# One span of edge rows per batch of four node tiles, and a transposing pass for x, in a two-layer graph kernel

### Which function is being tuned?

```python
def _L0_gnn_ref(h, mask, src, dst, W):
    msgs = h[src] * mask[:, None]
    neigh = jax.ops.segment_sum(msgs, dst, num_segments=h.shape[0])
    out = (1.0 + EPS) * h + neigh
    return out @ W.T
...
x = _layernorm(x + _L0_gnn_ref(x, edge_weight, src, dst, L0_gnn_W), axis=-1)
x = _layernorm(x + _L1_gnn_ref(x, edge_index, edge_type_5, ...), axis=-1)
```

### What does the change do?

The four windows of a batch become one span of 336 rows: two blocks of 128 rows and one of 80. Block 0 is compared with tiles 0 to 2, block 1 with tiles 0 to 3, block 2 with tile 3, so three one-hots of 384, 512 and 128 columns replace four of 128. The matmuls have the same widths. Two loads replace four, and the subtraction of the batch's first node becomes two instructions. The products of x with the identity are marked `is_transpose`. The setup tests, for the new limits, whether the edges fit. The second node stage keeps its windows.

```diff
+LAST_ROWS = 80
+SPAN = 2 * P + LAST_ROWS
+BLOCKS = [(P, 0, 3), (P, 1, BT), (LAST_ROWS, 3, BT)]
+HOTS = [sum(hi - lo for _, lo, hi in BLOCKS[:k]) * P for k in range(len(BLOCKS) + 1)]
...
+def load_span(sp, a, win, win_in, used, start, i, o):
+    sp.wait_ge(used, done(i * TB + o - WSLOTS))
+    sp.nop(nofuse=True)
+    w = o % WSLOTS
+    sp.dma_start(win[:, w, 0:2, :], a[bass.ds(start, 2 * P), :].rearrange("(k p) f -> p k f", p=P)).then_inc(win_in[w], 16)
+    sp.dma_start(win[0:LAST_ROWS, w, 2, :], a[2 * P:, :][bass.ds(start, LAST_ROWS), :]).then_inc(win_in[w], 16)
...
-        nc.vector.tensor_scalar(rel[:, u, :], win[:, w, :, F], m.batch_0[:, bass.ds(b, 1)], None,
-                                ALU.subtract).then_inc(rel_ok, 1)
+        nc.vector.tensor_scalar(rel[:, u, 0:2], win[:, w, 0:2, F], m.batch_0[:, bass.ds(b, 1)], None, ALU.subtract)
+        nc.vector.tensor_scalar(rel[0:LAST_ROWS, u, 2:3], win[0:LAST_ROWS, w, 2, F:F + 1],
+                                m.batch_0[0:LAST_ROWS, bass.ds(b, 1)], None, ALU.subtract).then_inc(rel_ok, 1)
...
-        for n in range(BT):
...
-                last = nc.vector.tensor_scalar(onehot[:, u, n, :], m.local_id[:, n * P:(n + 1) * P],
-                                               rel[:, u, n:n + 1], win[:, w, n, F + 1:F + 2], ALU.is_equal, ALU.mult)
...
+        for k, (rows, lo, hi) in enumerate(BLOCKS):
+            last = nc.vector.tensor_scalar(onehot[0:rows, u, HOTS[k]:HOTS[k + 1]], m.local_id[0:rows, lo * P:hi * P],
+                                           rel[0:rows, u, k:k + 1], win[0:rows, w, k, F + 1:F + 2],
+                                           ALU.is_equal, ALU.mult)
...
                     nc.tensor.matmul(every_fourth(ps_t[o % 4])[:, n, :], xg[:, s, (o % 2) * BT + n, :], m.ident[:],
-                                     start=(n == 0), stop=False)
+                                     start=(n == 0), stop=False, is_transpose=True)
...
-                        last = nc.tensor.matmul(ps_t[o % 4][:, n, :], win[:, o % WSLOTS, n, 0:F], onehot[:, u, n, :],
-                                                start=False, stop=(n == BT - 1))
+                    for k, (rows, lo, hi) in enumerate(BLOCKS):
+                        last = nc.tensor.matmul(ps_t[o % 4][:, lo:hi, :].rearrange("f n c -> f (n c)"),
+                                                win[0:rows, o % WSLOTS, k, 0:F], onehot[0:rows, u, HOTS[k]:HOTS[k + 1]],
+                                                start=False, stop=(k == len(BLOCKS) - 1))
```

More of the change, by code:

```diff
@@ L63 @@
 LATE_ROUNDS = 5
-MOST_AHEAD = (2 * AHEAD - 1) * P - (BT - 1) * P // 2
+LAST_ROWS = 80
+SPAN = 2 * P + LAST_ROWS
+BLOCKS = [(P, 0, 3), (P, 1, BT), (LAST_ROWS, 3, BT)]
+HOTS = [sum(hi - lo for _, lo, hi in BLOCKS[:k]) * P for k in range(len(BLOCKS) + 1)]
+MOST_AHEAD = min(2 * AHEAD * P - SPAN, (2 * AHEAD - 1) * P - (BT - 1) * P // 2)
 PAD_DST = 1 << 17
@@ L273, in setup @@
         window_f = sb("window_f", [1, NCH * HALF])
-        tile_id = sb("tile_id", [1, NCH * HALF])
-        lag = sb("lag", [1, NCH * HALF])
-        apart = sb("apart", [1, NCH * HALF - 1])
+        latest = sb("latest", [1, NCH * HALF])
+        over = sb("over", [1, 2 * NB + 3 * BATCHES])
         limits = sb("limits", [1, 4])
@@ L431, in _ @@
                            allow_small_or_imprecise_dtypes=True).then_inc(consts, 1)
-            nc.gpsimd.iota(tile_id[:], [[1, NCH * HALF]], base=0, channel_multiplier=0,
+            nc.gpsimd.iota(latest[:], [[P // 2, NCH * HALF]], base=MOST_AHEAD, channel_multiplier=0,
                            allow_small_or_imprecise_dtypes=True).then_inc(consts, 1)
@@ L533, in _ @@
             nc.vector.tensor_copy(m.window_i[:], window_f[:])
[L534 to L540, removed]
+            parts = [NB, NB, BATCHES, BATCHES - 1, BATCHES - 1]
+            apart, lag, third, fourth, whole = (over[:, sum(parts[:k]):sum(parts[:k + 1])] for k in range(5))
+            of_batch = window_f[:].rearrange("p (b n) -> p b n", n=BT)
+            begin, begin_next, last_tile = of_batch[:, :, 0], of_batch[:, 1:, 0], of_batch[:, :, BT - 1]
+            begin_most, last_most = of_batch[:, 0:BATCHES - 1, 0], of_batch[:, 0:BATCHES - 1, BT - 1]
+            nc.vector.scalar_tensor_tensor(apart, window_f[:, 1:], float(P), window_f[:, 0:NB], ALU.subtract, ALU.subtract)
+            nc.vector.tensor_tensor(lag, window_f[:, 0:NB], latest[:, 0:NB], ALU.subtract)
+            nc.vector.scalar_tensor_tensor(third, last_tile, float(2 * P), begin, ALU.subtract, ALU.subtract)
+            nc.vector.scalar_tensor_tensor(fourth, begin_most, float(P), last_most, ALU.add, ALU.subtract)
+            link(nc.vector.scalar_tensor_tensor(whole, begin_next, float(SPAN), begin_most, ALU.subtract, ALU.subtract))
+            link(nc.vector.tensor_reduce(limits[:, 0:1], over[:, 0:sum(parts)], AX.X, ALU.max))
+            link(nc.vector.tensor_scalar(limits[:, 2:3], limits[:, 0:1], 0.0, None, ALU.is_gt))
             dve.wait_ge(w_turned, 1)
@@ L877, in load_windows, with one_hots @@
         sp.dma_start(win[:, o % WSLOTS, n, :], a[bass.ds(start, P), :]).then_inc(win_in[o % WSLOTS], 16)
-def one_hots(nc, dve, m, win, win_in, rel, rel_ok, onehot, hot_ready, used, weighted):
+def load_span(sp, a, win, win_in, used, start, i, o):
[4 more added lines that the diff above has]
+    sp.dma_start(win[0:LAST_ROWS, w, 2, :], a[2 * P:, :][bass.ds(start, LAST_ROWS), :]).then_inc(win_in[w], 16)
+def one_hots(nc, dve, m, win, win_in, rel, rel_ok, onehot, hot_ready, used):
     def hots(i, o):
         b, u, w = i * TB + o, o % 2, o % WSLOTS
-        dve.wait_ge(win_in[w], (i * (TB // WSLOTS) + o // WSLOTS) * BT * 16 + BT * 16)
-        nc.vector.tensor_scalar(rel[:, u, :], win[:, w, :, F], m.batch_0[:, bass.ds(b, 1)], None,
-                                ALU.subtract).then_inc(rel_ok, 1)
+        dve.wait_ge(win_in[w], (i * (TB // WSLOTS) + o // WSLOTS) * 32 + 32)
+        nc.vector.tensor_scalar(rel[:, u, 0:2], win[:, w, 0:2, F], m.batch_0[:, bass.ds(b, 1)], None, ALU.subtract)
+        nc.vector.tensor_scalar(rel[0:LAST_ROWS, u, 2:3], win[0:LAST_ROWS, w, 2, F:F + 1],
+                                m.batch_0[0:LAST_ROWS, bass.ds(b, 1)], None, ALU.subtract).then_inc(rel_ok, 1)
         yield
@@ L891, in hots @@
         dve.wait_ge(used, done(b - 2))
-        for n in range(BT):
-            if weighted:
-                last = nc.vector.tensor_scalar(onehot[:, u, n, :], m.local_id[:, n * P:(n + 1) * P],
-                                               rel[:, u, n:n + 1], win[:, w, n, F + 1:F + 2], ALU.is_equal, ALU.mult)
[L896 to L899, removed]
+        for k, (rows, lo, hi) in enumerate(BLOCKS):
+            last = nc.vector.tensor_scalar(onehot[0:rows, u, HOTS[k]:HOTS[k + 1]], m.local_id[0:rows, lo * P:hi * P],
+                                           rel[0:rows, u, k:k + 1], win[0:rows, w, k, F + 1:F + 2],
+                                           ALU.is_equal, ALU.mult)
+            if k == len(BLOCKS) - 1:
                 last.then_inc(hot_ready, 1)
@@ L978, in layer0_nodes @@
             idx = sb(name + "idx", [P, RING, 4], I32)
-            win = sb(name + "win", [P, WSLOTS, BT, W])
-            rel = sb(name + "rel", [P, 2, BT])
-            onehot = sb(name + "onehot", [P, 2, BT, P])
+            win = sb(name + "win", [P, WSLOTS, len(BLOCKS), W])
+            rel = sb(name + "rel", [P, 2, len(BLOCKS)])
+            onehot = sb(name + "onehot", [P, 2, HOTS[-1]])
         yg = sb(name + "yg", [P, 2, GT, F])
@@ L1031, in step @@
                     sp.nop(nofuse=True)
-                    load_windows(sp, m.rows_d, win, win_in, yt_ready, starts, i, o)
+                    load_span(sp, m.rows_d, win, win_in, yt_ready, starts[o % GB * BT], i, o)
             steps(sp, step)
@@ L1080, in sum_up @@
                     nc.tensor.matmul(every_fourth(ps_t[o % 4])[:, n, :], xg[:, s, (o % 2) * BT + n, :], m.ident[:],
-                                     start=(n == 0), stop=False)
-                for n in range(BT):
-                    if from_sums:
+                                     start=(n == 0), stop=False, is_transpose=True)
+                if from_sums:
+                    for n in range(BT):
                         last = nc.tensor.matmul(every_fourth(ps_t[o % 4])[:, n, :], sg[:, y_slot(o), (o % 2) * BT + n, :],
                                                 m.ident[:], start=False, stop=(n == BT - 1))
-                    else:
-                        last = nc.tensor.matmul(ps_t[o % 4][:, n, :], win[:, o % WSLOTS, n, 0:F], onehot[:, u, n, :],
-                                                start=False, stop=(n == BT - 1))
+                else:
+                    for k, (rows, lo, hi) in enumerate(BLOCKS):
+                        last = nc.tensor.matmul(ps_t[o % 4][:, lo:hi, :].rearrange("f n c -> f (n c)"),
+                                                win[0:rows, o % WSLOTS, k, 0:F], onehot[0:rows, u, HOTS[k]:HOTS[k + 1]],
```

(3 more changed lines are left out.)

### Where does the old version spend its time?

How to read it: one execution, slowest core, us unless ns; L and a number is a source line. 1 busy time by engine, 2 the same in 40 slices (tenths; PEclk the granted TensorE clock), 3 DMA queues, 4 the chain that set the end, 5 groups by cost and what they waited for, 6 DMA issues and landing times. The chain is left out here.

```text
span 1575.7 us, 37936 instructions
## 1 busy us (share of the span) xinstructions
PE 1251.3 (79%) x10407; PEld 1183.2 (75%) x10408; DVE 1179.4 (75%) x5069; ACT 771.2 (49%) x2064; POOL 989.3 (63%) x1036
## 2 busy tenths in 40 slices
PE   3088898888762999999999999980048889888895
PEld 3088888888762999999999999980047767777774
DVE  2589987777562666666789899868938888878886
ACT  0046666666450222222222322220029999989998
POOL 3476555555304766666677676720029998989997
PEclk9599999999995999999999999995569999999998
DMA  5489999999962222222222222300067998889873
GB/s 106 122 228 270 288 280 274 283 269 291 197 162 89 74 72 72 73 69 71 69 74 72 72 73 72 75 15 1 0 157 198 236 231 227 224 218 231 232 217 103
DMA packets 270609, 239.78 MB, mean 152 GB/s; under 512 B 50005, under 2 KB 207202, under 8 KB 270506
## 3 DMA queue, kind: packets, MB, share of 16 engines
q1 hardware_dynamic: 174874, 132.70, 31.9%
q10 hardware_dynamic: 76176, 66.05, 14.0%
q0 software_dynamic: 19456, 39.82, 10.6%
HBM read 159.29 MB, written 79.04 MB: 151 GB/s over the span
## 5 line engine op out<-in xcount | busy, mean ns | idle before, releaser
L1508 POOL DMA_INDIRECT ae_rows<-x_d,ae_idx x392 | 382.6, 976 | 167.3 <-issue 107.0
L1051 POOL DMA_INDIRECT n_rows<-in_x,n_idx x196 | 198.5, 1013 | 84.5 <-issue 46.6
L1544 PE MATMUL ae_ps_qk<-ae_xt,w_qkv 128*128 128x128 f32 (+1 forms) x1960 | 237.1, 276 | 0.0
L1544 PEld LDWEIGHTS ae_ps_qk<-ae_xt,w_qkv 128*128 128x128 f32 x1960 | 228.8, 193 | 0.0
L2342 POOL TENSOR_TENSOR n_xbeta<-n_xg,bet_b 128x512 f32<-128x512 f32 x98 | 124.7, 1272 | 117.3 <-DMA n_xg<-x_d 117.3
L2244 PE MATMUL n_ps_t<-n_onehot,n_win 128*128 128x128 f32 x784 | 116.7, 294 | 80.1 <-DVE n_onehot L2379 79.9
L1738 DVE SCALAR_TENSOR_TENSOR ae_xt<-ae_types,ae_ps_t 128x256 f32<-128x256 bf16 (+1 forms) x490 | 170.7, 413 | 8.1 <-PE ae_ps_t L1534 7.8
L1080 PE MATMUL n_ps_t<-ident,n_xg 128*128 128x128 f32 x784 | 112.9, 289 | 80.0 <-DVE n_onehot L894 79.9
L2244 PEld LDWEIGHTS n_ps_t<-n_onehot,n_win 128*128 128x128 f32 x784 | 98.7, 198 | 97.7 <-DVE n_onehot L2379 69.5
L2256 PE MATMUL n_ps_h<-n_xg,ident 128*128 128x128 f32 x784 | 166.4, 295 | 0.0
L1080 PEld LDWEIGHTS n_ps_t<-ident,n_xg 128*128 128x128 f32 x784 | 98.5, 197 | 90.2 <-DVE n_onehot L894 68.9
(11 more groups left out here) (229 smaller groups left out, 2797.8 us busy)
## 6 DMA issues: line engine op xcount, KB each, us to landing
n_win<-rows_d SPq DMA_DIRECT2D x392, 65.0 KB
n_win<-att_d SPq DMA_DIRECT2D x392, 65.0 KB
n_xg<-in_x ACTq DMA_DIRECT2D x48, 512.0 KB
x_d<-n_yg ACTq DMA_DIRECT2D x48, 512.0 KB
n_xg<-x_d SPq DMA_DIRECT2D x48, 512.0 KB
out_x<-n_yg SPq DMA_DIRECT2D x48, 512.0 KB
rows_d<-n_rows ACTq DMA_DIRECT2D x49, 260.0 KB, 5.1
att_d<-msg SPq DMA_DIRECT2D x12, 1040.0 KB, 8.5
```

The lines of the kernel that those rows point to most:

```text
L1051: nc.gpsimd.indirect_dma_start(rows[:, o, k, 0:F], None, m.x, bass.IndirectOffsetOnAxis(idx[:, o, k:k + 1], axis=0)).then_inc(gathered[o], 16)
L1508: nc.gpsimd.indirect_dma_start(rows[:, s, side, b, :], None, m.x1_d, bass.IndirectOffsetOnAxis(idx[:, s, b, side:side + 1], axis=0)).then_ ...
L1544: last = nc.tensor.matmul(ps_qk[:, k, LO[r]:HI[r]], m.w_qkv[:, r, k, :], xt[:, u, side, AT[r]:AT[r + 1]], start=(k == 0 and r == 0), stop= ...
```

### What were the times without the change?

| what | value |
|---|---|
| median of three runs | 1562.87 us (1562.02 to 1563.3) |
| the profiled execution: its time, its span | 1577.69 us, 1575.7 us |
| first node stage, where nearly all its work lies | about 80 to 440 us of the span |
| batches multiplied from 100 to 400 us (640 passes at L1096, 8 a batch) | 80, so 3.75 us a batch |
| VectorE busy, 100 to 200 us and 300 to 400 us | 93.00 us and 74.91 us |
| window loads, each | 65.0 KB, four a batch |
| longest wait of VectorE, 200 to 400 us: for a window's landing | 34.2 us in total, 30 times |

### Did it help?

Faster: a run takes 1.1% less time than it did.

The changed kernel takes 1547.26 us (median of four runs, 1544.09 to 1551.5) against 1563.09 us before (1562.02 to 1568.53): a ratio of 0.9891, 95% interval 0.9868 to 0.9914. It is 1.1% faster. The two traces differ by more, 33.6 us of span, because the profiled execution of the kernel before was itself some 15 us above its median; so paces inside the stage are compared here, and times by the ratios.

What follows compares the result with a forecast made beforehand. DMA was taken to bound the stage, with TensorE bounding it after the change. Gains of 3 to 7 us from 200 us on, against 6 to 10 us lost early, net about 4 us slower: 1567 us, range 1547 to 1583 us.

Steps and rivals of the forecast that it cites:

- DMA is the bound before, and needs about 3.4 us a batch after.: Gather stage: DMA 96% busy at about 278 GB/s; 92 KB less of roughly 1040 KB a batch leaves about 3.4 us.
- x costs TensorE 0.44 us less.: TensorE, per batch: x drops from eight passes, taking 0.89 us, to four transposes 0.11 us apart, so 0.44 us less.
- TensorE's work becomes 3.3 + 0.85 - 0.44 = 3.7 us a batch, about the old pace, so the bound only moves from DMA to TensorE and little is won.: TensorE, per batch: 3.7 us against 3.75 us today; some 70 batches from 200 us on gain 0.05 to 0.1 us each.
- The 0.85 us: TensorE, per batch: added time for 1024 one-hot columns instead of 512, priced from eight passes of 128 taking 0.89 us.
- the base of 3.3 us: TensorE's work per batch before the change, taken as 87% busy at 3.75 us a batch.
- The way to the other side: Wide one-hots cost VectorE little more, TensorE gapless at 3.63 us: 98 batches gain 0.12 us each, 1551 us; faster chance 0.38.
- VectorE grows by 0.4 to 0.5 us a batch, and the first 100 us lose 6 to 10 us.: VectorE: one-hots grow from 4 x 0.33 us to 1.5 to 1.67 us, second subtraction up to 0.26 us; 6 to 10 us lost.
- The yardstick: VectorE instruction of 392 elements taking 0.54 us, used to price the wide one-hots at 1.5 to 1.67 us a batch.
- VectorE is the limit of the first 100 us of the stage.: First 100 us: VectorE, computing late constants, already 93% busy; 27 batches with 0.45 us more add 12 us, at most 7 fit.

### Why was the prediction wrong?

Main cause: the change is faster because the DMA engines set the pace before, at 279 GB/s, and each batch now moves 0.96 MB where it moved 1.06 MB; the pace in the undisturbed middle of the stage, from 200 to 350 us, fell from 3.80 to 3.41 us a batch (3.49 us in a second trace). With 512 rows a batch moved again, in four loads, and all compute as after the change, the pace went back to 3.80 us and the kernel took 1.0051 times the kernel before (interval 1.0027 to 1.0075). The four loads are not the reason: with the smaller span in four loads the kernel kept the gain, 0.9917 times the kernel before (interval 0.9891 to 0.9943). The transposing passes for x bring no measurable time of their own (0.9984, interval 0.9964 to 1.0005, when they alone were put into the kernel before), but without them the gain is gone: with x in two passes and the smaller span, TensorE ran without a gap at 3.75 us a batch and the kernel took 1.0011 times the kernel before. The change needs both halves.

The prediction said 1567 us, slower by a little, with a range of 1547 to 1583 us; measured were 1547.26 us, 1.1% faster. That lies just inside the range, but the sum behind it pointed the other way. Point by point:

- **DMA is the bound before, and needs about 3.4 us a batch after.** Right in size: 3.41 us in the first trace of the change, 3.49 us in the second, at 280 GB/s. That DMA alone sets the pace after the change is not shown: in the middle of the stage TensorE is busy 146.42 of 150 us and waits for one-hots for only 3.6 us.
- **x costs TensorE 0.44 us less.** Right: the start-to-start distance went from 0.89 to 0.44 us. The Trainium skill, in "TensorE: Matmul & The Clock Gate" under "Terms", calls the transposing mode four times faster for f32; this trace shows twice, one pass for two, each still 0.11 us.
- **TensorE's work becomes 3.3 + 0.85 - 0.44 = 3.7 us a batch, about the old pace, so the bound only moves from DMA to TensorE and little is won.** This is the step that failed, by two mis-sized terms. The 0.85 us were the price of 512 more columns of one-hots, counted as 1024 in place of 512. The code makes 896, since its second block meets three tiles and not four. At the prediction's own price (0.89 us for eight passes of 128 columns) the 384 more columns come to 0.67 us; measured were 1.51 us where the narrow products took 0.90, so 0.61 us more. The price by columns was thus nearly right: a pass of 384 columns took 0.32 us, one of 128 columns 0.11 us. The other term, the base of 3.3 us, was the busy share, 87% of 3.75 us; back to back, a batch of the kernel before takes 3.15 us (320.86 to 324.01 us in its trace). A busy share counts more than the work: there the same eight passes for x show 1.16 us right after a wait (at 156.31 us) and 1.06 us without one (at 320.86 us). 3.15 + 0.61 - 0.44 = 3.32 us, and a batch after the change that ran without a wait took 3.29 us (321.37 to 324.66 us in its trace). So TensorE did come close to being the bound, as was said, but at 3.3 us a batch, just below the 3.4 us of DMA, and not at 3.7 us. With the columns alone counted right the sum gives 3.53 us.
- **The way to the other side: wide one-hots cost VectorE little, and TensorE runs almost without gaps.** This is what came, at 3.41 us a batch where it was put at 3.63 us.
- **VectorE grows by 0.4 to 0.5 us a batch, and the first 100 us lose 6 to 10 us.** Wrong. The one-hots went from 1.22 to 1.17 us a batch, and a whole step of VectorE without a wait from 2.96 us (321.06 to 324.02 us, before) to 3.03 us (326.46 to 329.49 us, after). Here too 1024 columns were counted for 896, and the price was too high: a one-hot of 384 columns takes 0.45 us against 0.33 us for 128, 0.12 us for 256 more columns. The yardstick was an instruction of 392 elements at 537 ns, which reads and writes rearranged, strided views, unlike the one-hots. The Trainium skill, in "VectorE: DVE Perf Modes" under "Mode 2×_2P — use both read ports for one tensor", says that an f32 operation of one tensor and scalars goes at double rate from SBUF. The trace of the kernel before agrees: an addition of two tensors of 1568 columns took 1.78 us there, 1.1 ns a column, and an added column of a one-hot costs 0.5 ns. Why the yardstick missed it was not tried.
- **VectorE is the limit of the first 100 us of the stage.** Right as a limit, wrong as a loss. From 100 to 200 us VectorE is 97.6% busy after the change and 26.5 batches are done, against 26.6 before: no gain, but no loss. With the constants for later stages spread over twice as many batches, that part went to 3.59 us a batch against 3.70 us beside it.

So the gain lies mostly in the middle of the stage. From 200 to 350 us the two traces of the change finished 44 and 43 batches, the kernel before 39.5, and as many when only its x was transposed: 3.5 to 4.5 batches more at some 3.5 us, 12 to 16 us, of the 15.8 us between the medians. The stage's first multiplication by the weights also starts earlier, at 79.9 and 80.4 us in the two traces of the change against 85.8 us before; with x in two passes it starts at 83.4 us and with the span in four loads at 83.7 us, and what moves it was not found out. The slow end of the stage, in both kernels, was not taken apart.

### What carries over to other kernels?

Where the DMA engines are 96% busy, saved bytes turn into pace until the next engine stands in the way: here 10% fewer bytes made a batch 8 to 10% shorter. So take the next engine's floor from a batch that ran back to back in the trace, not from its busy share, and count the columns of each instruction from the code before pricing them. What three times the columns cost differs by engine and is read from rows of like shape and like access: here 2.9 times the time of a TensorE pass, but 1.4 times that of a VectorE one-hot. A half of a change that is worth nothing alone can still be what the other half needs.

### What did the runs show of the hardware?

The gather queue slows sharply at the end of its work. From the DMA view of the kernel before, from 200 to 400 us and then from 400 to 440 us (queue, kind, packets, MB, share of 16 engines):

```profile
q0 software_dynamic: 3404, 6.97, 13.3%
```

```profile
q0 software_dynamic: 438, 0.91, 42.8%
```

By share times 16 engines over packets, a packet takes 0.13 us in the first stretch and 0.63 us in the second, and the whole flow falls from 279 to 196 GB/s with the engines as busy as ever (share 0.97 and 1.00). The 16 gathers issued in the second stretch are the last of 196, and the last 16 tiles of indices are padding, all zero, so they fetch one row again and again. That this repetition is what slows them was only argued; no run changed it. The kernel after has the same slow end: 0.55 us a packet and 204 GB/s from 375 to 415 us.

When only the transposing passes were put in, TensorE had less to do and waited more for one-hots (32.4 us of gaps from 200 to 350 us, against 19.7 us before), and its granted clock over that stretch fell to 0.95, against 0.99 before and 1.00 after the change, where it hardly waits. One such wait, of 2.94 us, with TensorE and then the stretch from 212 to 214 us (its clock is the third number from the end):

```profile
210.96 1.11 PE L1080 MATMUL n_ps_t<-ident,n_xg 128*128 128x128 f32 x4 [2.94 <-DVE n_onehot L894]
211.87 1.91 PE L1087 MATMUL n_ps_t<-n_onehot,n_win 128*128 128x128 f32 x8
213.57 0.63 PE L1096 MATMUL n_ps_m<-w_nb,n_yt 128*128 128x128 f32 x2
```

```profile
212.00:214.00 2.00, 2.00 (x11) 2.00 (x10) 2.00 (x14) 1.10 (x4) 0.67 (x1) 0.50 0.88 232
```

Behind the wait the granted clock is 0.50, the lower of its two levels (1.2 and 2.4 GHz), and the eight one-hot passes take 1.70 us (211.87 to 213.57 us). In the next batch the same eight take 0.90 us again (216.96 to 217.86 us), and from 218 us on the granted clock is 1.00.
